# A fused attention and expert layer in float32: the value product on four 64x64 tiles, x1 transposes and gate in the values' PSUM bank

### What is the reference?

```python
qkv = rmsnorm(x, norm_w) @ w_qkv                 # 16 heads of 64
q, k = rope(q), rope(k)                          # within a sequence
k_s = concat(pm_k, k of the segment)             # 16 + 64 keys
v_s = concat(pm_v, v of the segment)
attn = softmax(mask(q_s @ k_s.T / 8))            # causal, memory always allowed
x = layernorm(x + (attn @ v_s) @ w_out + b_out)  # x1 in the kernel
g = softmax(x @ gate_w + gate_b); g = g * (g >= 0.1); g = g / sum(g)
x = layernorm(x + sum_e g[:, e] * (x @ expert_w[e] + expert_b[e]))
```

### What was edited?

In the second segment the two heads of a pair change places: scores of head hp in segment s go to score bank hp^s, and its values to the partitions of the other head, so that the probabilities, once transposed, lie there too. In `attend`, segment 0 reads rows and writes columns as before, and segment 1 reads the other half of the rows for the same columns. The two segments' outputs go to two banks, the one of the attention output and the one of the transposed probabilities, so `attend` waits until the transposed probabilities of the job after it are copied, and the transposes wait for the copy of the output. The memory product takes its weights in two halves of 64 columns, with a second `pmv_out` whose heads are swapped. The transposes of x1 and the gate's logits move to the values' bank; ScalarE copies both to SBUF inside the exponentials, rounds x1 from that copy, and in these steps the value projection comes after the query and key projection and waits for the copy.

```diff
--- before
+++ after
...
@@ -63,7 +64,8 @@
         norm_sb = sb("norm_sb", [P, 1])
         pmk_sb = sb("pmk_sb", [P, 2 * CH, PM])
-        pmv_sb = sb("pmv_sb", [P, 2 * CH, 2 * PM])
+        pmv_sb = sb("pmv_sb", [P, 2 * CH, 2, PM])
+        pmv_swap = sb("pmv_swap", [P, 2 * CH, 2, PM])
         mask_sb = sb("mask_sb", [P, 4 * SEG], BF16)
@@ -112,8 +114,10 @@
         rs1 = sb("rs1", [P, TILES])
         x1 = sb("x1", [P, TILES, DIM])
+        x1T = sb("x1T", [P, 2, P])
         x1T_hi = sb("x1T_hi", [P, TILES, P], F32R)
         x1T_lo = sb("x1T_lo", [P, TILES, P], F32R)
+        gate_out = sb("gate_out", [P, 2, EXPERTS])
         logit = sb("logit", [P, 2, EXPERTS])
@@ -137,12 +141,13 @@
         ps_v = psum("ps_v", 1)
         ps_s = psum("ps_s", 2)
-        ps_t = psum("ps_t", 1)
-        ps_o = psum("ps_o", 1)
+        ps_to = psum("ps_to", 2)
         ps_p = psum("ps_p", 1)
         score = ps_s[:, :, 0:4 * KEYS].rearrange("p b (i k) -> p b i k", k=KEYS)
-        ps_x1T = ps_t[:, 0, 0:2 * P]
-        ps_gate = ps_t[:, 0, 2 * P:2 * P + 2 * EXPERTS]
+        ps_t, ps_o = ps_to[:, 0:1, :], ps_to[:, 1:2, :]
+        ps_out = ps_to[:, :, 0:CH * SEG].rearrange("p b (c q) -> p b c q", q=SEG)
+        ps_x1T = ps_v[:, 0, 0:2 * P]
+        ps_gate = ps_v[:, 0, 2 * P:2 * P + 2 * EXPERTS]
 
...
@@ -516,21 +525,34 @@
                 act.wait_ge(t_ready, n + 1)
                 wait(act, o_ready, n - 1)
-                nc.scalar.copy(probT_seg[:, i % 2, :, :].rearrange("p c q -> p (c q)"), ps_t[:, 0, :])
+                nc.scalar.copy(probT_seg[:, i % 2, :, :].rearrange("p c q -> p (c q)"), ps_t[:, 0, :]
+                               ).then_inc(t_copied, 1)
                 wait(act, p_ready, n - 3)
-                nc.scalar.copy(probT_pm[:, i % 4, :], ps_v[:, 0, 0:P]).then_inc(t_copied, 1)
+                nc.scalar.copy(probT_pm[:, i % 4, :], ps_v[:, 0, 0:P]).then_inc(pm_copied, 1)
 
             def copy_output(n, r):
 
                 act.wait_ge(o_ready, n + 1)
                 wait(act, p_ready, n - 1)
-                nc.scalar.copy(outT[:, r, :, :].rearrange("p c q -> p (c q)"), ps_o[:, 0, :]).then_inc(o_copied, 1)
+                nc.scalar.copy(outT[:, r, :, :].rearrange("p c (s q) -> p s c q", q=SEG), ps_out[:, ::-1, :, :]
+                               ).then_inc(o_copied, 1)
+
+            def copy_x1(group, b):
+
+                act.wait_ge(x1T_ready, 2 * group + b + 1)
+                wait(act, x1_split, 2 * group + b)
+                nc.scalar.copy(x1T[:, :, :].rearrange("p t q -> p (t q)"), ps_x1T).then_inc(x1T_copied, 1)
 
             def round_x1(group, b):
 
-                act.wait_ge(x1T_ready, 2 * group + b + 1)
-                nc.scalar.copy(x1T_hi[:, 2 * b:2 * b + 2, :].rearrange("p t q -> p (t q)"), ps_x1T
-                               ).then_inc(x1_rounded, 1)
+                act.wait_ge(x1T_copied, 2 * group + b + 1)
+                nc.scalar.copy(x1T_hi[:, 2 * b:2 * b + 2, :], x1T[:, :, :]).then_inc(x1_rounded, 1)
+
+            def copy_gate(group, b):
+
+                act.wait_ge(gate_ready, 2 * group + b + 1)
+                wait(act, logit_copied, 2 * group + b)
+                nc.scalar.copy(gate_out[:, :, :].rearrange("p t e -> p (t e)"), ps_gate).then_inc(gate_copied, 1)
 
@@ -543,13 +565,17 @@
                 if at(g, u, 0, 0):
 
-                    act.wait_ge(pmv_mult, 2)
-                    for h in range(2):
-                        nc.scalar.copy(pmv_out[:, h, :], ps_p[:, 0, P * h:P * h + P]).then_inc(pmv_set, 1)
+                    act.wait_ge(pmv_mult, 4)
+                    nc.scalar.copy(pmv_out[:, :, :, :].rearrange("p s h d -> p (s h d)"), ps_p[:, 0, :]
+                                   ).then_inc(pmv_set, 1)
                 if u == 2 and inside(g + 1, GROUPS):
 
                     act.wait_ge(xT_ready, g + 2)
                     nc.scalar.copy(xT_hi[:, :], ps_o[:, 0, :]).then_inc(xT_rounded, 1)
+                if at(g, u, -1, 4):
+
+                    act.wait_ge(ld["pmv"], 16)
+                    nc.scalar.copy(pmv_swap[:, :, :, :], pmv_sb[:, :, ::-1, :]).then_inc(pmv_swapped, 1)
                 if at(g, u, -1, 2):
@@ -568,6 +594,10 @@
                     wait(act, norm_done, n - 1)
                     for i in range(HALF):
+                        if i == MID and pair(g, u, AT_X1):
+                            copy_x1(*pair(g, u, AT_X1))
+                        if i == MID and pair(g, u, AT_GATE):
+                            copy_gate(*pair(g, u, AT_GATE))
                         last = nc.scalar.activation(prob[:, r, i, :], score[:, i % 2, i // 2, :], ACT.Exp,
@@ -583,8 +613,9 @@
                     for s in range(SEGS):
                         for hp in range(2):
+                            row = SEG * (hp ^ s)
                             last = nc.scalar.copy(
-                                values[DH * hp:DH * hp + DH, (u + LEAD_QK) % JOBS, s, :, :].rearrange("p c d -> p (c d)"),
+                                values[row:row + SEG, (u + LEAD_QK) % JOBS, s, :, :].rearrange("p c d -> p (c d)"),
                                 ps_v[SEG * s:SEG * s + SEG, 0, CH * DH * hp:CH * DH * hp + CH * DH])
@@ -608,7 +639,9 @@
             copy_output(LAST - 1, 1)
             for b in range(2):
+                copy_x1(GROUPS - 1, b)
                 round_x1(GROUPS - 1, b)
+                copy_gate(GROUPS - 1, b)
                 gate_exponentials(GROUPS - 1, b)
@@ -696,15 +729,16 @@
 
                 dve.wait_ge(x1_rounded, 2 * group + b + 1)
-                nc.vector.tensor_tensor(x1T_lo[:, 2 * b:2 * b + 2, :].rearrange("p t q -> p (t q)"), ps_x1T,
+                nc.vector.tensor_tensor(x1T_lo[:, 2 * b:2 * b + 2, :].rearrange("p t q -> p (t q)"),
+                                        x1T[:, :, :].rearrange("p t q -> p (t q)"),
                                         x1T_hi[:, 2 * b:2 * b + 2, :].rearrange("p t q -> p (t q)").bitcast(F32),
                                         ALU.subtract).then_inc(x1_split, 1)
 
             def gate_logits(group, b):
 
                 count = 2 * group + b + 1
-                dve.wait_ge(gate_ready, count)
-                nc.vector.tensor_tensor(logit[:, :, :], ps_gate.rearrange("p (t e) -> p t e", e=EXPERTS),
+                dve.wait_ge(gate_copied, count)
+                nc.vector.tensor_tensor(logit[:, :, :], gate_out[:, :, :],
                                         row_bias_sb[:, DIM:ROWB].unsqueeze(1).to_broadcast([P, 2, EXPERTS]), ALU.add
@@ -944,7 +978,7 @@
                 h, j = i // 4, i % 4
                 wait(pe, v_copied, m)
-                wait(pe, t_copied, m - LEAD_QK)
+                wait(pe, pm_copied, m - LEAD_QK)
                 if isinstance(m, int) and m == 0:
@@ -969,8 +1003,7 @@
 
                 pe.wait_ge(x1_done, 4 * group + 2 * b + 2)
-                wait(pe, logit_copied, 2 * group + b)
-                wait(pe, t_copied, after)
+                wait(pe, pm_copied, after)
                 for i in range(2):
@@ -1019,8 +1052,10 @@
                 pe.wait_ge(o_copied, p + 1)
                 dst = ps_p[:, 0, P * t:P * t + P]
-                mm(dst, probT_pm[:, i % 4, :], pmv_out[:, h, :], start=h == 0 and t == 0, stop=False,
-                   skip_group_check=True)
+                for s in range(SEGS):
+                    cols = slice(SEG * s, SEG * s + SEG)
+                    mm(ps_p[cols, 0, P * t:P * t + P], probT_pm[:, i % 4, cols], pmv_out[:, s, h, :],
+                       start=h == 0 and t == 0, stop=False, skip_group_check=True)
                 for c in range(CH):
@@ -1031,9 +1066,8 @@
                     for s in range(SEGS):
                         for hp in range(2):
-                            rows = slice(DH * hp, DH * hp + DH)
-                            last = mm(ps_o[rows, 0, P * c + SEG * s:P * c + SEG * s + SEG],
-                                      values[rows, i, s, c, :],
+                            rows = slice(SEG * (hp ^ s), SEG * (hp ^ s) + SEG)
+                            last = mm(ps_out[DH * hp:DH * hp + DH, 1 - s, c, :], values[rows, i, s, c, :],
                                       probT_seg[rows, i % 2, c, SEG * s:SEG * s + SEG], start=True, stop=True,
@@ -1058,7 +1092,7 @@
                         for b in range(2):
                             rows, cols = slice(SEG * b, SEG * b + SEG), slice(SEG * s, SEG * s + SEG)
-                            mm(score[cols, b, :, 0:SEG], identb_sb[rows, rows],
+                            mm(score[cols, b ^ s, :, 0:SEG], identb_sb[rows, rows],
                                mask_sb[rows, :].rearrange("p (i k) -> p i k", k=SEG), start=True, stop=False,
@@ -1066,7 +1100,7 @@
                                 rows, cols = slice(DH * hp, DH * hp + DH), slice(SEG * s, SEG * s + SEG)
                                 tok = t * P + SEG * s
-                                last = mm(score[cols, hp, c, :], qT[h][rows, c, tok:tok + SEG],
```

(50 more changed lines are left out.)

### Where does the old version spend its time?

How to read it: one execution, slowest core, us unless ns; L and a number is a source line. 1 busy time by engine, 2 the same in 40 slices (tenths; PEclk the granted TensorE clock), 3 DMA queues, 4 the chain that set the end, 5 groups by cost and what they waited for, 6 DMA issues and landing times.

```text
span 531.5 us, 17937 instructions
## 1 busy us (share of the span) xinstructions
PE 473.4 (89%) x6320; PEld 386.8 (73%) x6320; DVE 382.9 (72%) x950; ACT 371.3 (70%) x1635; POOL 359.2 (68%) x457
## 2 busy tenths in 40 slices
PE   1947888989999999999999999999999999888772
PEld 0535677768887888788887888788878888677651
DVE  4944598666778877688776788687777887754575
ACT  4357777877788777787787787887787777677210
POOL 2635646666778787867787786877786777744444
PEclk9987999999999999999999999999999999999966
DMA  7244533434333433333343333333333332310001
GB/s 210 73 102 117 140 102 75 101 83 109 77 98 85 107 76 91 95 88 99 90 102 79 101 87 94 89 107 78 88 96 85 102 94 72 81 49 10 13 1 30
DMA packets 104183, 46.19 MB, mean 87 GB/s; under 512 B 76496, under 2 KB 95440, under 8 KB 104112
## 3 DMA queue, kind: packets, MB, share of 16 engines
q1 hardware_dynamic: 104112, 45.19, 33.1%
HBM read 9.77 MB, written 2.10 MB: 22 GB/s over the span
## 4 chain that ended last, share of the span: by engine, by line
PE 46%; DVE 14%; POOL 11%; ACT 9%; issue 9%; SPq 5%; DMA 4%; POOLq 0%; DVEq 0%; ACTq 0%
PE ps_o L1035 6%; ACT prob L571 6%; DVE prod L807 6%; PE ps_p L1025 5%; SPq L384 4%; PE ps_t L1010 4%; PE ps_qk L965 4%; PE ps_s L1069 4%; PE ps_qk L967 3%; PE ps_qk L966 3%; DMA x_in<-in_x 3%; POOL roped L480 3%; POOL roped L486 2%; POOL prob_seg L422 2%; DVE z L763 2%
## 5 line engine op out<-in xcount | busy, mean ns | idle before, releaser
L571 ACT ACTIVATE prob<-ps_s,neg_max 128x80 f32<-128x80 f32 x512 | 160.2, 354 | 4.0 <-DVE neg_max L829 4.0
L807 DVE TENSOR_TENSOR prod<-ps_qk,angle 128x512 f32<-128x512 f32 x248 | 155.8, 680 | 8.7 <-PE ps_qk L967 8.0
L480 POOL TENSOR_TENSOR roped<-prod 128x512 f32<-128x512 f32 x64 | 82.4, 1288 | 102.9 <-DVE prod L807 102.8
L586 ACT COPY values<-ps_v 64x256 f32<-64x256 f32 x256 | 94.0, 367 | 38.3 <-PE ps_v L953 35.2
L571 ACT ACTIVATION_READ_ACCUMULATOR prob<-ps_s,neg_max 128x1 f32 x512 | 119.8, 234 | 0.0
L829 DVE TENSOR_REDUCE neg_max<-ps_s 128x8 f32<-128x640 f32 x64 | 52.5, 820 | 57.5 <-PE ps_s L1069 57.3
L422 POOL TENSOR_TENSOR prob_seg<-prob,rden 128x512 f32<-128x512 f32 x64 | 66.9, 1045 | 29.0 <-DVE rden L868 29.0
L486 POOL TENSOR_TENSOR roped<-prod 128x512 f32<-128x512 f32 x64 | 82.9, 1295 | 0.0
L519 ACT COPY probT_seg<-ps_t 128x512 f32<-128x512 f32 x64 | 37.5, 586 | 62.5 <-PE ps_v L1014 62.3
L1035 PE MATMUL ps_o<-probT_seg,values 64*64 64x64 f32 x2048 | 73.5, 221 | 0.1
L1035 PEld LDWEIGHTS ps_o<-probT_seg,values 64*64 64x64 f32 x2048 | 64.7, 134 | 7.9 <-issue 0.3
(11 more groups left out here) (116 smaller groups left out, 905.4 us busy)
## 6 DMA issues: line engine op xcount, KB each, us to landing
kT<-roped SPq DMA_DIRECT2D x256, 64.0 KB, 2.1
qT<-roped SPq DMA_DIRECT2D x252, 64.0 KB, 2.0
x_in<-in_x SPq DMA_DIRECT2D x8, 256.0 KB, 2.9
x_res<-in_x SPq DMA_DIRECT2D x8, 256.0 KB, 3.1
out_dram<-r_x SPq DMA_DIRECT2D x16, 128.0 KB, 1.9
angle<-in_cos SPq DMA_DIRECT2D x16, 64.0 KB, 2.2
angle<-in_sin SPq DMA_DIRECT2D x16, 64.0 KB, 2.5
qT<-in_wqk SPq DMA_DIRECT2D x2, 256.0 KB, 5.6
```

Of the source, the lines that this page charges most:

```text
L480: pool.tensor_tensor(roped[:, q, 0, :], prod[:, r, 0, :], prod[:, r, 1, :], ALU.subtract).then_inc(add_done[0], 1)
L571: last = nc.scalar.activation(prob[:, r, i, :], score[:, i % 2, i // 2, :], ACT.Exp, bias=neg_max[:, r, i:i + 1], accum_out=den[:, r, i:i ...
L586: last = nc.scalar.copy(values[DH * hp:DH * hp + DH, (u + LEAD_QK) % JOBS, s, :, :].rearrange("p c d -> p (c d)"), ps_v[SEG * s:SEG * s + ...
L807: last = nc.vector.tensor_tensor(prod[:, r, k, :].rearrange("p (t q) -> p t q", q=P), bank[:, part, :].rearrange("p (t q) -> p t q", q=P), ...
```

### What were the times without the change?

| what | value |
|---|---|
| median of 3 runs | 534.32 us (532.66 to 534.53) |
| the profiled execution, its time / its span | 533.35 us / 531.5 us |
| PE (TensorE matmul) busy | 473.4 us, 89% |
| PEld (TensorE weight load) busy | 386.8 us, 73% |
| DVE (VectorE) busy | 382.9 us, 72% |
| ACT (ScalarE) busy | 371.3 us, 70% |
| POOL (GpSimd) busy | 359.2 us, 68% |
| mean granted TensorE clock | 0.974 of full speed |

### What did the forecast say?

TensorE was taken to bound the middle of the run. 534.3 - 31 (value product) + 12 (memory halves) + 3 (x1 and gate copies) = 518 us, 8 times in 10 between 507 and 530.

### What happened to the run time?

Slower: a run takes 3.4% more time than it did.

The changed kernel takes 552.32 us (median of 4 runs, 550.64 to 552.97), against 534.40 us for the kernel before in the same comparison: 1.0338 times, 95% interval 1.0307 to 1.0369, so 18 us slower.

The account below looks back on a forecast made before the run.

Parts of the forecast that it names:

- a step of 6.78 us with hardly a gap in TensorE's timeline: Mid-run, one of 64 steps from value product to the next: TensorE is the limit, so time taken from it shows almost in full.
- The value product goes from 1.08 to 0.60 us: Value product, 32 matmuls on TensorE: with swapped heads it visits four quadrants instead of two, gaining 0.48 us per step.
- The 31 us that were counted for it: Value product over the whole run: the gain of 0.48 us per step in 64 steps, about 31 us.
- The halves of the memory product cost 0.15 to 0.25 us a step: Memory product as four half-width matmuls: halves overlap at 0.22 us, but switching tile size costs about 0.1 us, maybe twice.
- the term of 12 us in the sum: Memory product over the whole run: the cost of its halves, 0.15 to 0.25 us per step, some 12 us.
- The copy of x1 and of the gate costs 3 us: ScalarE's copies of x1 and gate: they add waits ahead of the values in a few steps, about 3 us in all.
- The wait for the copy of the same step's transposes: Value product waiting for ScalarE's 0.59 us copy of the same step's transposed probabilities: the output product of 1.2 us covers it.
- The strongest way to a slower kernel: Memory halves run serially (+0.22 us, plus 0.2 us switching), new ScalarE waits add 0.15 us a step: 541 us; slower, chance 0.08.

### Why was the prediction wrong?

The prediction was 518 us, a gain of 16 us; the kernel takes 552.3 us, a loss of 18 us.

**The main cause of the loss is what was done to make room for the tiles: the move of the x1 transposes and the gate to the values' bank.** With only that move (ScalarE's copies inside the exponentials, the value projection last in those steps) the kernel took 548.1 us, 14 us of the 18 us. A group of 8 steps in the middle of the run takes 57.82 us before, 59.58 us with the move alone and 59.56 us with the whole change. So in the middle the tiles, the halves of the memory product and the new waits cancel. With only the memory product cut into halves the kernel took 547.6 us, 13 us more than before; what the faster value product gives is no more than enough to pay for that.

**Nothing stood against the loss, because TensorE time saved is hardly time saved in this kernel.** The prediction read from a step of 6.78 us with hardly a gap in TensorE's timeline that time taken from it would show almost in full. That is the step that failed. TensorE is over 90% busy in slices 10 to 34 of the 40 (in slices 9 and 35 it is 80 to 90%), and it is still not the limit there. With the x1 transposes and the gate taken off TensorE, some 14 us of its busy time, the kernel was only 1.7 us faster (532.2 us). On that base the value product on four quadrants, with the memory product whole, took another 16.5 us off TensorE's busy time between 110 and 445 us, and the kernel took 538.5 us. The mean group was 57.8 us before, 57.9 us without x1 and gate on TensorE, and 58.0 us with the tiles as well. With the next group's x_in loaded earlier the two kernels took 530.2 us with the tiles and 530.0 us without. TensorE then waits for x1, the rotary products, the normalised probabilities, the moved q and the weighing of experts. The kernel before stands on a ridge: more work on TensorE costs at once (13 us for the 22 us put on by the halves), less work gains nearly nothing.

**The tiles also cost clock at both ends of the run, which the prediction did not have.** In the first group TensorE, done sooner with its work, waits 2.13 us for the normalised probabilities in place of 1.57 us, and behind that wait its granted clock is 0.57 for 4 us, where it is 1.00 in the kernel before; the step takes 9.5 us in place of 7.6 us. All five kernels measured with the tiles show this drop, and none of the five without. The tiles on the base without x1 and gate took 6 us more than that base, with the groups in the middle only 0.14 us apart; the last 70 us took 4.8 us longer, at a granted clock of 0.86 in place of 0.91.

Point by point:

- *The value product goes from 1.08 to 0.60 us, by the score product's pace on four quadrants.* Right for the product: 0.63 us, 32 records as before. The 31 us that were counted for it did not come. The Trainium skill, "TensorEngine Tiling (Array Packing)", section Key Properties, says that different tiles can work in parallel; the trace agrees, since the same 32 matmuls of the same size take 0.45 us less when they visit four quadrants.
- *The halves of the memory product cost 0.15 to 0.25 us a step.* The mechanism was right, the size was not: 0.35 us, of which 0.09 us lie ahead of the halves, 0.11 us behind them in the output product, and 0.15 us in the halves themselves (0.37 us for four, where the whole product took 0.22 us). Alone that was 13 us, and the term of 12 us in the sum was not far off. The Trainium skill, "TensorEngine Tiling (Array Packing)", section Key Properties, says that a change of the tiling mode, and not only of the tile, drains TensorE; the 0.09 and 0.11 us at the two changes of shape fit that.
- *The copy of x1 and of the gate costs 3 us.* Mis-sized by more than four times: 14 us alone. Only the waits for the copies were counted. What costs is mostly the order, as the trace of the move alone shows: its two delays make 1.5 us of the 1.76 us that a group grows. In the two steps of a group with x1 the query and key projection, without the values before it, follows the experts by 0.60 us in place of 0.23 us, as VectorE still reads its bank; and in two other steps the transpose of the memory probabilities, which shares the values' bank, follows the others of its step by 0.87 us in place of 0.49 us, since the values are copied late. Copying the gate's logits after the last exponential gave back 3 us of it.
- *The wait for the copy of the same step's transposes is covered by the output product.* Right in seven steps of eight. Once a group ScalarE first waits for x_in (1.15 us in the step shown), then squares it, and the value product stands for 0.84 us. With the tiles as the only change on the kernel without x1 and gate on TensorE, loading x_in earlier gave back 8 us, and 2 us without the tiles. In the traces about 3 us of that difference lie ahead of the last wait for x_in, the rest in the last stretch of the run, where no x_in is loaded.
- *The strongest way to a slower kernel was given as halves that do not overlap and longer waits on ScalarE, 541 us.* By its own terms it comes to 540 us, or 543 us with the 3 us for the copies. It named two of the places, but put no price on the order of the value projection.

It stays open which link caps the group at some 57 us once TensorE is relieved. The candidates are what TensorE then waits for: x1, the rotary products, the normalised probabilities, the moved q and the weighing of experts; none was removed by itself. Nor was the value projection put first again with the rest of the move kept, or the whole change run with the memory product uncut.

### What carries over to other kernels?

An engine that is busy for 98% of the middle of the span (328.6 of 335 us here) is not yet the limit of it: take a piece of its work away and see whether the time moves, before trading other engines' slack for its time. When an operand moves into a bank that another stage uses, price the order that this forces on both stages, and not only the copies. Time saved on a waiting engine can come back as a longer wait and a lower granted clock: compare the granted clock of the same stretch in both profiles. A wait added to a product is as safe as the worst thing that its releaser does once in a while: read all steps of the period, not a clean one.

### What did the runs show of the hardware?

- A change of the array's shape costs about 0.1 us each time: projection to halves 0.33 us where 0.23 us is the pace, and the output product 1.09 us behind the halves where it took 0.98 us.
- The granted clock of TensorE fell behind an idle stretch that was half a microsecond longer: at the same place of the program, 0.57 to 0.71 from 76 to 80 us behind waits of 1.96 to 2.19 us in five kernels, 1.00 behind waits of 1.56 to 1.64 us in the five others. Eight output matmuls took 2.08 us there in the changed kernel and 1.06 us in the kernel before.
- Two products of 64 columns on the two column halves took 0.37 us for the four records, where the single product of 128 columns takes 0.22 us; two such products in a row would be 0.44 us. How much of the 0.15 us is lack of overlap and how much the change of shape, no run separates.
- Keeping the x1 transposes and the gate in free columns of the score banks, in place of the values' bank, was not tried, as ScalarE reads those banks at that time. The Trainium skill, "PSUM — Partial Sum Buffer", section PSUM bank collisions raise a hardware error, tells to guard PSUM by bank and quadrant and not by address; no run here shows a collision.
